# Second attention: the rows of both norms written by ACT tile by tile, and the turn of the second norm and the router later on TensorE

## The edit

ACT gets two functions: it writes the rows of each norm with one activation per tile, scale and bias being that tile's columns, half a batch at a time. POOL keeps only the addition of the experts. In ACT's list the four halves stand between exponentials, and the copies `high` of the turned rows move behind `exp(u, 5)`. On TensorE `turn_f` goes behind `scores(u, 7)` and `route` behind `av(u, 6)`; on DVE `mean_f` and `route` go behind the last tile.

```diff
@@ -1478,41 +1478,8 @@
             pool.wait_ge(S["gated"], u)
             pool.tensor_tensor(h[:, cols], back[u % 2][:, :], h[:, cols], ALU.add).then_inc(S["h2"], 1)
 
-        def normal(dst, src, r, shift, s_mid, s_out, before):
-
-            for hf in halves:
-                tiles = slice(HT * hf, HT * hf + HT)
-                pool.tensor_tensor(dst[:, tiles, :], src[:, tiles, :],
-                                   r[:, tiles].unsqueeze(2).to_broadcast([P, HT, P]),
-                                   ALU.mult).then_inc(S[s_mid], 1)
-            for hf in halves:
-                tiles = slice(HT * hf, HT * hf + HT)
-                pool.wait_ge(S[s_mid], before + hf + 1)
-                pool.tensor_tensor(dst[:, tiles, :], dst[:, tiles, :],
-                                   shift[:, tiles].unsqueeze(2).to_broadcast([P, HT, P]),
-                                   ALU.add).then_inc(S[s_out], 1)
-
-        def normal_x(u):
-
-            pool.wait_ge(S["nm"], 2 * u)
-            need(pool, S["xs"], 8 * (u - 1))
-            need(pool, S["x_ps"], 2 * (u - 1))
-            normal(xn[u % 2], h[:, u * SEQ:(u + 1) * SEQ].rearrange("p (a d) -> p a d", a=TPB),
-                   rs, nm1, "xc", "xn", 2 * (u - 1))
-
-        def normal_f(u):
-
-            pool.wait_ge(S["nm_f"], 2 * u + 2)
-            need(pool, S["hT_ps"], 2 * u)
-            normal(xf, h3[u % 2], rs_f, nm1_f, "xfc", "xf", 2 * u)
-
-        for u in range(B):
-            if u + 1 < B:
-                add_experts(u + 1)
-            if u + 1 < B:
-                normal_x(u + 1)
-            if u > 0:
-                normal_f(u - 1)
+        for u in range(1, B):
+            add_experts(u)
 
     def tensor(pe):
         def scores(u, kt):
@@ -1638,12 +1605,12 @@
             if u + 1 < B:
                 keys(u + 1)
             scores(u, 6)
-            turn_f(u - 1)
             av(u, 4)
             scores(u, 7)
+            turn_f(u - 1)
             av(u, 5)
+            av(u, 6)
             route(u - 1)
-            av(u, 6)
         av(B - 1, 7)
         values(B - 1)
         expert(B - 2)
@@ -1689,6 +1656,23 @@
             act.wait_ge(S["rs_l"], 2 * hf + 1)
             act.activation(rs_f[:, tiles], lv_f[:, tiles], ACT.Exp, scale=-0.5).then_inc(S["rs_l"], 1)
 
+        def normal_x(u, hf):
+            act.wait_ge(S["nm"], 2 * u)
+            need(act, S["xs"], 8 * (u - 1))
+            need(act, S["x_ps"], 2 * (u - 1) + hf)
+            for q in range(HT * hf, HT * hf + HT):
+                ins = act.activation(xn[u % 2][:, q, :], tile(h, u, q), ACT.Identity,
+                                     scale=rs[:, q:q + 1], bias=nm1[:, q:q + 1])
+            ins.then_inc(S["xn"], 1)
+
+        def normal_f(u, hf):
+            act.wait_ge(S["nm_f"], 2 * u + 2)
+            need(act, S["hT_ps"], 2 * u)
+            for q in range(HT * hf, HT * hf + HT):
+                ins = act.activation(xf[:, q, :], h3[u % 2][:, q, :], ACT.Identity,
+                                     scale=rs_f[:, q:q + 1], bias=nm1_f[:, q:q + 1])
+            ins.then_inc(S["xf"], 1)
+
         def normal(q):
             return act.activation(xf[:, q, :], h3[(B - 1) % 2][:, q, :], ACT.Identity,
                                   scale=rs_f[:, q:q + 1], bias=nm1_f[:, q:q + 1])
@@ -1696,7 +1680,9 @@
         for kt in range(6):
             exp(0, kt)
         rsqrt(mv[:, :, 1], lv[:, :], rs[:, :], "st", "rs", 1)
+        normal_x(1, 0)
         exp(0, 6)
+        normal_x(1, 1)
         high(x_hi, "x_ps", "x_hi", 1)
         exp(0, 7)
         high(k_hi, "k_ps", "k_hi", 1)
@@ -1711,16 +1697,22 @@
             if nxt:
                 rsqrt(mv[:, :, 1], lv[:, :], rs[:, :], "st", "rs", u + 1)
             exp(u, 3)
+            if nxt:
+                normal_x(u + 1, 0)
             exp(u, 4)
+            if nxt:
+                normal_x(u + 1, 1)
             rsqrt(mv_f[:, :, 1], lv_f[:, :], rs_f[:, :], "st_f", "rs_f", u)
+            exp(u, 5)
             if nxt:
                 high(x_hi, "x_ps", "x_hi", u + 1)
-            exp(u, 5)
+            normal_f(u - 1, 0)
             if nxt:
                 high(k_hi, "k_ps", "k_hi", u + 1)
             exp(u, 6)
+            normal_f(u - 1, 1)
+            exp(u, 7)
             turned(u - 1)
-            exp(u, 7)
             route(u - 1)
         act.wait_ge(S["av_l"], 1)
         act.activation(half(aT, 0), half(ps_a, 0), ACT.Copy).then_inc(S["aT"], 1)
@@ -1907,10 +1899,10 @@
             top(u, 6)
             scaled(u, 5)
             scaled(u, 6)
+            top(u, 7)
+            scaled(u, 7)
             mean_f(u - 1)
-            top(u, 7)
             route(u - 1)
-            scaled(u, 7)
         added(B - 1, 0)
         stats_last(0)
         added(B - 1, 1)
```

## The program it belongs to

```python
def _L1_attn_ref(x, Wq, bq, Wk, bk, Wv, bv):
    ...
    scores = jnp.einsum('bqd,bkd->bqk', q, k) / scale
    attn = jax.nn.softmax(scores, axis=1)
    out = jnp.einsum('bqk,bkd->bqd', attn, v)
    return out

def _L1_ffn_ref(x, Wg, bg, We, be):
    scores = jax.nn.softmax(jnp.mean(x, axis=1) @ Wg + bg, axis=-1)
    idx = jnp.argmax(scores, axis=-1)
    gate = jnp.take_along_axis(scores, idx[:, None], axis=-1)
    y = jnp.einsum('bsd,bdo->bso', x, We[idx]) + be[idx][:, None, :]
    return gate[:, :, None] * y
...
h = h + _L1_attn_ref(_layernorm(h, axis=-1), ...)
h = h + _L1_ffn_ref(_layernorm(h, axis=-1), ...)
```

## Baseline

| | before |
|---|---|
| median of 3 runs | 756.16 us (756.09 to 757.95) |
| time of the profiled execution | 755.68 us |
| its span | 753.9 us |
| PE busy | 677.8 us, 90% of the span |
| DVE busy | 518.4 us, 69% |
| ACT busy | 410.3 us, 54% |
| POOL busy | 274.4 us, 36% |

### Its profile

The page is one execution under the profiler, slowest core; times in us unless marked ns, Lnnn a source line. Parts: engine busy times, 40 slices in busy tenths (PEclk is TensorE's granted clock), DMA queues, the critical chain, the costliest instruction groups (busy, mean ns, idle before and its releaser), DMA issues.

```text
span 753.9 us, 15200 instructions
## 1 busy us (share of the span) xinstructions
PE 677.8 (90%) x5080; PEld 502.2 (67%) x5080; DVE 518.4 (69%) x1493; ACT 410.3 (54%) x850; POOL 274.4 (36%) x309
## 2 busy tenths in 40 slices
PE   2788999999999998729999999899999999999984
PEld 1556666666666666519999998646666666666654
DVE  2266787777777777565657657468797987978644
ACT  3557777778777775523343643334454535445342
POOL 1111333334333433343666655542451624424020
PEclk9999999999999999858999999999999999999997
DMA  7300000000000000034432221210012020000001
GB/s 214 108 5 5 18 19 19 19 19 19 19 19 18 20 18 23 12 88 113 147 108 74 78 73 48 81 56 2 21 36 57 0 57 1 28 29 1 29 0 57
DMA packets 51028, 33.16 MB, mean 44 GB/s; under 512 B 14468, under 2 KB 47480, under 8 KB 50712
## 3 DMA queue, kind: packets, MB, share of 16 engines
q1 hardware_dynamic: 45372, 22.35, 11.0%
q0 software_dynamic: 4416, 9.09, 3.4%
q10 hardware_dynamic: 1164, 0.76, 0.4%
HBM read 18.90 MB, written 14.72 MB: 45 GB/s over the span
## 4 chain that ended last, share of the span: by engine, by line
PE 78%; DVE 10%; issue 3%; ACT 3%; POOL 2%; DMA 2%; ACTq 0%; POOLq 0%; DVEq 0%; SPq 0%
PE p_ps_a L1540 13%; PE ps_y L1137 9%; PE p_ps_r L493 5%; PE p_ps_s L482 4%; PE p_ps_s L1527 4%; PE p_ps_s L1529 4%; PE p_ps_s L1528 4%; DVE p_prob L806 3%; PE p_ps_r L498 3%; PE ps_h L1127 2%; PE ps_h L1128 2%; PE ps_h L1129 2%; PE p_ps_m L537 2%; PE p_ps_m L431 2%; DVE p_stat L792 2%
## 5 line engine op out<-in xcount | busy, mean ns | idle before, releaser
L1664 ACT ACTIVATE p_prob<-p_ps_s,p_top_n 128x1024 f32<-128x1024 f32 x64 | 71.4, 1116 | 130.2 <-DVE p_top_n L1745 130.2
L1540 PE MATMUL p_ps_a<-p_prob,p_xs 128*128 128x512 f32 x256 | 121.4, 596 | 1.7 <-DVE p_xs L1753 1.7
L1745 DVE TENSOR_REDUCE p_top_n<-p_ps_s 128x1 f32<-128x1024 f32 x64 | 78.0, 1218 | 26.1 <-PE p_ps_s L1529 25.4
L1100 POOL DMA_INDIRECT yt_dram<-y_sb,to x74 | 72.2, 975 | 61.6 <-DVE y_sb L1248 44.6
L806 DVE TENSOR_TENSOR p_prob<-p_ps_s,p_causal 128x1024 f32<-128x1024 f32 x64 | 78.0, 1219 | 12.2 <-PE p_ps_s L482 12.2
L376 POOL DMA_INDIRECT xs_dram<-p_send,p_row_i x64 | 62.7, 980 | 39.8 <-ACT p_send L773 18.9
L1137 PE MATMUL ps_y<-w,hid 128*128 x592 | 72.1, 275 | 0.5 <-DVE y_sb L1248 0.5
L1540 PEld LDWEIGHTS p_ps_a<-p_prob,p_xs 128*128 128x128 f32 x256 | 45.1, 190 | 38.9 <-issue 36.8
L1527 PE MATMUL p_ps_s<-p_x_hi,p_k_hi 128*128 128x512 f32 x128 | 67.5, 527 | 3.0 <-ACT p_prob L1664 2.4
L385 POOL TENSOR_TENSOR p_x_lo<-p_xnT,p_x_hi 128x512 fp32r<-128x512 f32 x16 | 20.5, 1280 | 135.6 <-ACT p_xnT L662 135.6
L1137 PEld LDWEIGHTS ps_y<-w,hid 128*128 128x128 f32 x592 | 69.2, 192 | 0.7 <-issue 0.7
(11 more groups left out here) (275 smaller groups left out, 1616.4 us busy)
## 6 DMA issues: line engine op xcount, KB each, us to landing
xe<-xs_dram SPq DMA_DIRECT2D x37, 129.0 KB, 2.2
out<-p_o_sb SPq DMA_DIRECT2D x16, 256.0 KB, 2.4
p_back<-yt_dram SPq DMA_DIRECT2D x7, 512.0 KB, 4.6
w<-in_L_ffn_w SPq DMA_DIRECT2D x12, 256.0 KB, 5.3
yt_dram<-y_sb,to POOLq DMA_INDIRECT x74
xs_dram<-p_send,p_row_i POOLq DMA_INDIRECT x64, 2.4
we<-in_L_ffn_We SPq DMA_DIRECT2D x4, 256.0 KB, 3.0
be<-in_L_ffn_be SPq DMA_DIRECT2D x1, 1024.0 KB, 5.6
```

The lines of the kernel that those rows point to most:

```text
L1100: pool.indirect_dma_start(out=m.yt_dram, in_=y_sb[(j - 1) % NY][:, s, :], in_offset=None, out_offset=bass.IndirectOffsetOnAxis(ap=to[(j - ...
L1540: mm = pe.matmul(half(ps_a, hf), xs[i][:, :], half(prob[i], hf), start=(kt == 0), stop=(kt == TPB - 1))
L1664: act.activation(prob[(8 * u + kt) % NP][:, :], ps_s[kt % 2][:, :], ACT.Exp, bias=top_n[:, kt:kt + 1], accum_out=sum_s[:, kt:kt + 1]).then ...
L1745: dve.tensor_reduce(top_n[:, kt:kt + 1], ps_s[kt % 2][:, :], AXX, ALU.max, negate=True).then_inc(S["top"], 1)
```

## Timing with the edit

Slower: a run takes 3.0% more time than it did.

The changed kernel takes 780.14 us (779.14 to 781.97, 4 runs) against 756.78 us of the kernel before in the same runs: a ratio of 1.0301, 95% interval 1.0279 to 1.0322. It is 23.4 us slower. The forecast of 773 us had the direction and most of the places, but 7 us, nearly a third of the loss, lay outside it, and the result stands at the upper end of its range of 761 to 780 us (on the 756.16 us that the forecast started from, the ratio makes 778.9 us).

The account below looks back on a forecast made before the run. TensorE was taken to bound the second attention, so ACT's late rows only add waits: some 3 us per batch in six batches, 18 us, less about 1 us at the stage's ends, gives 773 us, 8 in 10 between 761 and 780.

Parts of the forecast that it names:

- TensorE sets the pace, so there was nothing to win: Steady batch: TensorE busy 32.10 of 32.1 us, matrix work unchanged, so relieving POOL shortens a batch by almost nothing.
- The cost comes from ACT's queue, not from ACT's load: ACT has the idle time for 6.8 us more per batch, but not in the right places of its in-order queue.
- The three waits of a batch: TensorE waits at first norm's turn (1.2 us), key projection (0.9) and second norm's turn (1.1), some 3 us per batch.
- The first term: First norm's turn: second half stands behind an exponential, ready about 591.6 where TensorE wants it at 590.4, 1.2 us stall.
- Less about 1 us for the vector engine's relief at the ends of the stage: Ends of the stage: vector engine, relieved of POOL's disturbance, gives back about 1 us of the 18 us loss.
- The six batches taken as 18 us: Third stage: some 3 us lost per batch in six batches, 18 us together.
- The later turn and router were taken as free: TensorE's queue: second norm's turn two steps later and router later; the forecast gave these moves no cost of their own.
- The way to the other side: Rival: ACT's tiles cost much less than 0.42 us, vector engine moves earlier, TensorE never waits, 755 us; faster 0.07.

## Review

### Why the prediction had the direction and the main waits right, and was 7 us short

**TensorE sets the pace, so there was nothing to win.** Right. Before, TensorE was busy for all of a steady batch; the number of matrix instructions did not change (5080), and the waits put into its queue made the batch longer by nearly as much.

**The cost comes from ACT's queue, not from ACT's load.** Right, and this is the main cause of the slower kernel: ACT writes the rows behind exponentials that stand ahead of them in its queue, so TensorE finds them unfinished. A steady batch grew from 32.0 to some 35 us, while ACT was busy for only 21.08 of 35.23 us. With exactly the same ACT work, but both halves of the first norm and the copies placed one exponential earlier, the kernel took 772.55 us in place of 780.14. With the rows given back to POOL and every other move kept, it took 764.31 us. That is 15.8 us less, and two causes are in it: with the rows on ACT but POOL's additions held to their old pace it took 774.3 us, so 10.0 us come from the rows in ACT's queue and 5.8 us from what POOL did without them. The remaining 6.9 us over the kernel before (757.45 us in the same runs) come from the other moves.

**The three waits of a batch.** The forecast was 1.2 us at the second half of the first norm's turn, 0.9 at the key projection behind it, and 1.1 at the second half of the second norm's turn. The trace has 1.72, 0.77 and 0.72 us: 3.2 us for "some 3". The near sum is in part luck. The first term was right for the reason given, but only where POOL was silent: in the three turns with no addition of POOL ahead of them 1.1 to 1.2 us were lost, and the exponential ahead of the second half ended just before TensorE began its turn; in the other three an addition stretched a vector row from 0.16 to 0.79 us, the exponential ended 0.4 us after that beginning, and the loss was 1.72 us. A batch without any addition of POOL took 34.46 us, 2.4 us more than before, not 3. Waits of one in-order chain also hide each other: when the first two were taken away, the third grew from 0.72 to 1.57 us.

**"Less about 1 us for the vector engine's relief at the ends of the stage" is the step that failed.** The forecast took POOL, rid of the rows, as an engine that disturbs the vector engine less. Fewer vector rows were stretched indeed, but those that were lay on the chain. POOL's additions now waited for nothing but their data, so several ran back to back in the first batch. A scaling of the values, for which TensorE waited 2.33 us, took 2.38 us there, and the two small rows that make the first norm's shift took 1.43 and 1.83 us. The stretches of the stage up to the first and the second turn grew by 3.5 and 3.3 us. With POOL held to its old pace, by two waits on the counters of the finished rows, the kernel took 774.3 us, 5.8 us less, with those three rows at 0.29, 0.17 and 0.17 us. The end of the stage did give back 1.8 us, but through TensorE's wait of 1.70 us for POOL's rows, which is gone, and not through the vector engine. So the two ends together were not -1 but about +5 us, and this is most of what the forecast of 773 us lacked. The six batches taken as 18 us measured 18.2 (15.8 in five, 2.4 in the last), and 1.2 us of the difference between the two traces lies ahead of the changed code.

**The later turn and router were taken as free.** They were not, and the changed kernel only hides it. With the rows on POOL, the moves alone cost 0.97% (764.31 us), and still 0.59% (762.37 us) with the copies of the turned rows put back to their old place: there the router waits 1.44 us a batch for the mean, since sums and mean now come behind the last maximum and exponential, and POOL's addition stretches a vector row on that chain to 1.88 us. In the changed kernel that wait is absent; with POOL paced, so that its additions fall into each batch, 0.63 us of it came back, and in the one batch that had none left the router waited for nothing.

**The way to the other side** was that ACT's tiles cost much less than 0.42 us and the vector engine moves everything earlier. Four tiles took 1.64 us, 0.41 us each, and the exponentials did not move far enough; TensorE waited in every batch.

### What to carry to other kernels

When a task goes to another engine, don't compare its busy time with that engine's idle time: find the instruction of the in-order queue that it will stand behind, when that one is released, and when the reader wants the result. Ask also what the relieved engine does next: work that was paced only by its place in the queue runs as early as its data allow, and may fall on rows of another engine that are on the chain. When a forecast sums several waits of one chain, test them one by one and together, as removing one lengthens the next.

### What the runs showed of the hardware

A 128x8 row of the vector engine, 0.17 us by itself, took 1.43 and 1.83 us, and a 128x128 row of 0.29 us took 2.38 in the first batch of the changed kernel, each ending within 0.1 us of the end of a POOL tensor operation that had started first. It looks like waiting for POOL's whole instruction, not like a share of its speed. The maxima over 128x1024 from PSUM, beside the same POOL work, kept their 1.2 us. By the Trainium skill, "SBUF — State Buffer", section "Who interferes with whom", a vector instruction in a mode of two ports, which a `tensor_scalar` can enter, or one with two inputs in SBUF against a POOL instruction that reads SBUF, is blocked, if the other was issued first, until that one has finished, and a `tensor_reduce` on this chip is not. The trace agrees, with the ends above and the 1.2 us of the maxima.

An ACT row of 128x128 with scale and bias from columns is listed at 482 ns, but four in a row took 1.64 us, 0.41 us each. By the Trainium skill, "ScalarE: Activation LUTs", section "What ACT_TABLE_LOAD costs", an activation with immediate scale and bias takes 186 ns and 0.833 ns for an element, each operand that is a column adds about 93 ns, and activations back to back overlap by about 93 ns. With two columns and 128 elements that is, as an estimate from that page, 479 ns for one and 386 ns from one to the next. The trace agrees with the first (482 ns) and comes close to the second (0.41 us).
